# Order of ScalarE's work in the first two pairs of tiles of a Strassen-style FFN kernel

## The diff under test

The load and the add of T1 go ahead of those of T3. ScalarE negates B22 before it rounds B12 and B22; it takes the first exponentials before the high part of `lora_b`, and rounds T3 after its negation and after the first `mid`. T1 is rounded and the mixing weights of the third pair of tiles are placed after T2's negation. In the second pair the copy of P1 and the high part of A22 come ahead of the wait for T4's add. The second transposition of `mid` goes to the bank of C12 (`pc`), behind the product A21 by B12 and the two adds out of `pa` and `pc`, in place of the bank `pd`. VectorE's order follows.

```diff
--- before.py
+++ after.py
@@ -266,8 +266,8 @@
             sp.dma_start(b_raw, base_t[2, :, :]).then_inc(b_in, 16)
             sp.dma_start(c_raw[:, :], base_t[1, :, :]).then_inc(c_in, 16)
             sp.dma_start(d_raw, base_t[3, :, :]).then_inc(d_in, 16)
+            sp.dma_start(w_raw[w_block(T1)], base_t[1, :, :]).then_inc(t1_in, 16)
             sp.dma_start(w_raw[w_block(T3)], base_t[1, :, :]).then_inc(t3_in, 16)
-            sp.dma_start(w_raw[w_block(T1)], base_t[1, :, :]).then_inc(t1_in, 16)
             sp.dma_start(lb_raw[:, :], lora_b.rearrange("e r d -> (e r) d")).then_inc(lb_in, 16)
 
             def mixing_bias(t, m):
@@ -394,12 +394,12 @@
                     nc.gpsimd.tensor_tensor(o, o, u2[:, :], ALU.add).then_inc(done, 1)
 
             def first_pair():
+                pool.wait_ge(t1_in, 16)
+                pool.wait_ge(neg_b11_set, WP)
+                add_to(T1, 0, t1_made)
                 pool.wait_ge(t3_in, 16)
                 pool.wait_ge(neg_b22_set, WP)
                 add_to(T3, 1, t3_made)
-                pool.wait_ge(t1_in, 16)
-                pool.wait_ge(neg_b11_set, WP)
-                add_to(T1, 0, t1_made)
                 pool.wait_ge(w_lo_set[B11], WP)
                 pool.wait_ge(neg_t3_set, WP)
                 add_to(T2, 0, t2_made)
@@ -536,10 +536,10 @@
                                           skip_group_check=True)
                 return mm
 
-            def transpose_mid(t):
+            def transpose_mid(t, to=pd):
 
                 pe.wait_ge(route_step, ROUTE * t + ROUTE)
-                nc.tensor.transpose(pd[:, 0:P], mid[:, :], ident[:, :]).then_inc(mid_tr, 1)
+                nc.tensor.transpose(to[:, 0:P], mid[:, :], ident[:, :]).then_inc(mid_tr, 1)
 
             def wait_mid(t):
                 pe.wait_ge(mid_hi_ready, t + 1)
@@ -612,16 +612,17 @@
                 wait_mid(0)
                 plain_up_base(0, pa)
                 up(1, pc, False, plain_up)
-                transpose_mid(1)
                 for j in range(HALF):
                     mix_chunk(1, 3, j)
-                wait_mid(1)
                 for j in range(HALF):
                     mm = plain(*a21, *b12, pd, j, True)
                 mm.then_inc(a21_mm, 1)
+                pe.wait_ge(plain_out, 2)
+                transpose_mid(1, pc)
                 for j in range(HALF):
                     mm = plain(*a22, *b22, pd, j, False)
                 mm.then_inc(p4_mm, 1)
+                wait_mid(1)
                 plain_up_base(0, pb)
                 up(1, pd, False, plain_up)
 
@@ -797,12 +798,12 @@
                 act.wait_ge(route_step, ROUTE * t + 2)
                 nc.scalar.activation(exps[:, :], logits[:, :], ACT.Exp, bias=neg_max[:, :]).then_inc(exps_ready, 1)
 
-            def split_mid(t, up_done, count):
+            def split_mid(t, up_done, count, of=pd):
                 act.wait_ge(mid_tr, t + 1)
                 if up_done is not None:
 
                     act.wait_ge(up_done, count)
-                nc.scalar.activation(mid_hi[:, :], pd[:, 0:P], ACT.Copy).then_inc(mid_hi_ready, 1)
+                nc.scalar.activation(mid_hi[:, :], of[:, 0:P], ACT.Copy).then_inc(mid_hi_ready, 1)
 
             def keep_p1(p):
                 act.wait_ge(p1_mm, p + 1)
@@ -824,52 +825,55 @@
                 act.wait_ge(b_in, 16)
                 for n in range(WP):
                     take_hi(B21, n)
+                act.wait_ge(d_in, 16)
+                negate(B22, 1, neg_b22_set)
                 act.wait_ge(c_in, 16)
                 for n in range(WP):
                     nc.scalar.activation(w_hi[w_piece(T4, n)], c_raw[half_block(n)], ACT.Copy).then_inc(b12_hi_set, 1)
-                act.wait_ge(d_in, 16)
                 for n in range(WP):
                     take_hi(B22, n)
-                negate(B22, 1, neg_b22_set)
                 for m in range(2):
                     place_mix(1, m)
+                exponents(0)
                 act.wait_ge(lb_in, 16)
                 nc.scalar.activation(lb_hi[:, :], lb_raw[:, :], ACT.Copy).then_inc(lb_hi_set, 1)
-                exponents(0)
                 act.wait_ge(t3_made, 16)
-                for n in range(WP):
-                    take_hi(T3, n)
                 act.wait_ge(t1_made, 16)
                 negate(T3, 0, neg_t3_set)
                 exponents(1)
                 act.wait_ge(bias_out, 16)
                 split_mid(0, None, 0)
                 for n in range(WP):
+                    take_hi(T3, n)
+                split_high(A11, 1, y_ready, 6)
+                split_mid(1, plain_up, 2, pc)
+                act.wait_ge(t2_made, 16)
+                negate(T2, 1, neg_t2_set)
+                split_high(A12, 1, y_ready, 8)
+                for n in range(WP):
                     take_hi(T1, n)
-                split_high(A11, 1, y_ready, 6)
-                split_mid(1, plain_up, 2)
-                split_high(A12, 1, y_ready, 8)
                 for m in range(2):
                     place_mix(2, m)
-                act.wait_ge(t2_made, 16)
-                negate(T2, 1, neg_t2_set)
                 split_high(S3, 1, s3_set, 1)
                 for n in range(WP):
                     take_hi(T2, n)
 
             def body(p, k):
-                split_high(S2, p, s2_set, p)
                 if second(p):
+                    keep_p1(p)
+                    split_high(A22, p, y_ready, 4 * p + 4)
+                    split_high(S2, p, s2_set, p)
                     act.wait_ge(t4_made, 16)
-                split_high(S1, p, s1_set, p)
-                if second(p):
+                    split_high(S1, p, s1_set, p)
                     act.wait_ge(a21_mm, 1)
                     for n in range(WP):
                         take_hi(T4, n)
                 else:
+                    split_high(S2, p, s2_set, p)
+                    split_high(S1, p, s1_set, p)
                     split_mid(2 * p - 1, up12_mm, p - 1)
-                keep_p1(p)
-                split_high(A22, p, y_ready, 4 * p + 4)
+                    keep_p1(p)
+                    split_high(A22, p, y_ready, 4 * p + 4)
                 split_high(S4, p, s4_set, p)
                 exponents(2 * p)
                 if not last(p):
@@ -1033,9 +1037,9 @@
                                         gate[:, :].unsqueeze(2).broadcast_to([P, E, R]),
                                         ALU.mult).then_inc(route_step, 1)
 
-            def split_mid(t):
+            def split_mid(t, of=pd):
                 dve.wait_ge(mid_hi_ready, t + 1)
-                nc.vector.tensor_tensor(mid_lo[:, :], pd[:, 0:P], mid_hi[:, :].bitcast(f32),
+                nc.vector.tensor_tensor(mid_lo[:, :], of[:, 0:P], mid_hi[:, :].bitcast(f32),
                                         ALU.subtract).then_inc(mid_lo_ready, 1)
 
             def add_into(k, s, half, src, done):
@@ -1137,12 +1141,12 @@
                 dve.wait_ge(plain_up, 2)
                 dve.wait_ge(res_in[0][0], 16)
                 add_into(0, 0, 0, pa[:, BASE], plain_out)
-                split_mid(1)
                 add_into(0, 0, 1, pc[:, :], plain_out)
+                add_bias(1, 3)
                 dve.wait_ge(neg_t3_set, WP)
                 for n in range(WP):
                     take_lo(T3, n)
-                add_bias(1, 3)
+                split_mid(1, pc)
                 split_low(A12, 1)
                 for m in range(2):
                     scale_mix(2, m, scaled)
```

## What the kernel has to compute

```python
def moe_lora(x, base_W, router_W, lora_A, lora_B):        # L0_ffn
    base = jnp.einsum('bsd,od->bso', x, base_W)
    logits = jnp.einsum('bsd,ed->bse', x, router_W)
    probs = jax.nn.softmax(logits, axis=-1)
    top_vals, top_idx = jax.lax.top_k(probs, 2)
    rw = top_vals / jnp.sum(top_vals, axis=-1, keepdims=True)
    w_dense = jnp.sum(jax.nn.one_hot(top_idx, 8) * rw[..., None], axis=-2)
    mid = jnp.einsum('bsd,edr->bser', x, lora_A) * w_dense[..., None]
    return base + jnp.einsum('bser,erd->bsd', mid, lora_B) * 2

def cond(x, embedding, ...):                              # L0_cond
    att = softmax(gelu(gelu(embedding @ W0 + b0) @ W1 + b1) @ W2 + b2)
    agg_w = jnp.einsum('bk,koi->boi', att, weight[..., 0])
    return jnp.einsum('boi,bih->boh', agg_w, x) + (att @ bias_k)[:, :, None]

out = x + moe_lora(cond(x, cond_128, ...), base_W, router_W, lora_A, lora_B)
# x 128x64x1024 float32, base_W 1024x1024, 8 experts of rank 16
```

## The kernel as it stood

| what | value |
|---|---|
| median of 3 runs | 977.23 us (976.99 to 978.82) |
| the profiled execution's own time | 977.48 us |
| its span | 975.7 us |
| PE busy | 952.4 us, 98% |
| DVE busy | 748.8 us, 77% |
| ACT busy | 239.1 us, 25% |
| POOL busy | 304.9 us, 31% |
| longest chain, by engine | PE 93%, DMA 2%, DVE 2%, ACT 2% |

### One profiled run, no edit

The page is one execution under the profiler, slowest core; times in us unless marked ns, Lnnn a source line. Parts: engine busy times, 40 slices in busy tenths (PEclk is TensorE's granted clock), DMA queues, the critical chain, the costliest instruction groups (busy, mean ns, idle before and its releaser), DMA issues.

```text
span 975.7 us, 17914 instructions
## 1 busy us (share of the span) xinstructions
PE 952.4 (98%) x5747; PEld 879.4 (90%) x5747; DVE 748.8 (77%) x1650; ACT 239.1 (25%) x545; POOL 304.9 (31%) x235
## 2 busy tenths in 40 slices
PE   8869999999999999999999999999999999999998
PEld 6758999999999999999999999999999999999996
DVE  5687877777887777787777787777787777787774
ACT  5632222222222222222222222221222221222210
POOL 3123223333213333213333213333313333312331
PEclk9979999999999999999999999999999999999999
DMA  9782434233433233433333433323433323433311
GB/s 364 191 224 78 133 94 131 88 108 122 134 104 117 95 109 113 134 109 112 100 104 113 134 109 111 110 94 113 134 111 109 112 92 113 134 113 108 132 43 48
DMA packets 46833, 117.03 MB, mean 120 GB/s; under 512 B 20448, under 2 KB 20576, under 8 KB 45536
## 3 DMA queue, kind: packets, MB, share of 16 engines
q1 hardware_dynamic: 45968, 112.59, 34.9%
q0 software_dynamic: 576, 4.19, 2.2%
q10 hardware_dynamic: 272, 0.03, 0.0%
HBM read 79.01 MB, written 33.59 MB: 115 GB/s over the span
## 4 chain that ended last, share of the span: by engine, by line
PE 93%; DMA 2%; DVE 2%; ACT 2%; issue 1%; POOL 0%; POOLq 0%; DVEq 0%; ACTq 0%
PE pc L497 17%; PE pb L508 13%; PE pa L508 13%; PE y_ps L469 11%; PE pb L511 10%; PE pa L511 9%; PE pd L497 9%; PE pc L552 5%; PE pd L552 4%; DMA w_raw<-neg 2%; PE pd L542 1%; ACT neg L741 1%; ACT w_hi L735 0%; DVE out_sb L1043 0%; PE pb L428 0%
## 5 line engine op out<-in xcount | busy, mean ns | idle before, releaser
L394 POOL TENSOR_TENSOR out_sb<-out_sb,u 128x512 f32<-128x512 f32 x93 | 132.2, 1453 | 208.6 <-DVE u L1078 208.6
L469 PE MATMUL y_ps<-mix_w,x_sb 128*128 128x128 f32 x1024 | 195.6, 276 | 0.0
L469 PEld LDWEIGHTS y_ps<-mix_w,x_sb 128*128 128x128 f32 x1024 | 169.0, 191 | 12.0 <-issue 0.5
L364 POOL TENSOR_TENSOR ya<-ya 128x512 f32<-128x512 f32 x31 | 41.3, 1332 | 395.7 <-DVE ya L983 395.7
L983 DVE TENSOR_TENSOR ya<-y_ps,bias_sb 128x512 f32<-128x512 f32 x128 | 87.7, 685 | 37.2 <-PE y_ps L469 33.4
L508 PE MATMUL pa<-w_hi,a_hi 128*128 128x376 f32 x248 | 98.3, 396 | 9.6 <-ACT p L813 9.6
L497 PE MATMUL pc<-w_hi,s_hi 128*128 128x512 f32 x248 | 102.4, 413 | 0.0
L497 PE MATMUL pc<-w_hi,s_lo 128*128 128x512 f32 x248 | 97.5, 393 | 0.0
L497 PE MATMUL pc<-w_lo,s_hi 128*128 128x512 f32 x248 | 96.9, 391 | 0.0
L805 ACT ACTIVATE mid_hi<-pd 128x128 fp32r<-128x128 f32 x64 | 17.7, 277 | 283.9 <-PE pd L542 283.9
L798 ACT ACTIVATE exps<-logits,neg_max 128x8 f32<-128x8 f32 x64 | 19.2, 301 | 262.1 <-DVE neg_max L1000 262.1
(11 more groups left out here) (214 smaller groups left out, 2528.8 us busy)
## 6 DMA issues: line engine op xcount, KB each, us to landing
x_sb<-in_x SPq DMA_DIRECT2D x64, 512.0 KB, 3.8
out_sb<-in_x SPq DMA_DIRECT2D x64, 512.0 KB, 4.3
out<-out_sb SPq DMA_DIRECT2D x64, 512.0 KB, 2.7
w_raw<-in_base_t SPq DMA_DIRECT2D x5, 1024.0 KB, 14.0
w_raw<-neg POOLq DMA_DIRECT2D x4, 1024.0 KB, 8.4
bias_sb<-bias_rows SPq DMA_DIRECT2D x62, 64.0 KB, 4.8
c_raw<-in_base_t SPq DMA_DIRECT2D x1, 1024.0 KB, 12.2
w_raw<-in_side SPq DMA_DIRECT2D x1, 544.0 KB, 8.9
```

The lines of the kernel that those rows point to most:

```text
L364: nc.gpsimd.tensor_tensor(y_block(0, 1), y_block(0, 1), y_block(0, 0), ALU.subtract).then_inc(s3_set, 1)
L394: nc.gpsimd.tensor_tensor(o, o, u2[:, :], ALU.add).then_inc(done, 1)
L469: mm = nc.tensor.matmul(y_ps[q % 2][:, j * P:(j + 1) * P], x_sb[m][:, c * P:(c + 1) * P], mix_w[m][:, :], start=True, stop=True)
```

## Expected

The prediction took TensorE as what the kernel runs on, idle twice behind ScalarE's waits for accumulating DMAs. 18.4 - 2.4 - 2.6 - 2 - 2 = 9.4 us won, 977.2 to 967.8 us, range 962.5 to 972.5 us.

## Timing with the edit

About level: a run takes 0.35% less time than it did.

The changed kernel takes 974.46 us (median of 10, 972.65 to 977.19) against 977.9 us (976.99 to 979.11) before: a ratio of 0.9965, 95% interval 0.9953 to 0.9976. It is faster by 3.4 us, where 9.4 us was forecast. Executions of one kernel lie some microseconds apart, so medians are compared, and the profile of each kernel is one execution. The profiled execution took 975.49 us, its span is 973.7 us, 2.0 us shorter than before.

A forecast was written before the change was run, and what follows sets the result against it.

The forecast's parts named there:

- the two waits that were to go: TensorE idle 4.7 us before the first tile's up-projection (split of mid) and 9.6 us before A12 (copy of P1).
- four terms for what would stay: Taken off 18.4 us: 2.4 us first wait, 2.6 us its clock loss, 2 us T2's add, 2 us VectorE.
- All that could be won, 18.4 us: TensorE's two idle stretches and the low clock after each: 4.7 + 9.6 + 2.6 + 1.5 us.
- 5.0 us that stay in the first stretch: Before the up-projection: second add lands only some 2 us sooner; half the wait, 2.4 us, and 2.6 us clock loss stay.
- 2 us of waiting because T2's add comes ahead of the mixing weights: The new order puts T2's add ahead of placing the next mixing weights; estimated 2 us of waiting there.
- The copy of P1 no longer waits for T4, so 9.6 us of waiting and 1.5 us of clock go: Before the A12 product: TensorE's 9.6 us wait and the 1.5 us clock loss after it vanish.
- 2 us for VectorE: VectorE, busy 8.84 of 9.70 us while TensorE stood still; TensorE, sooner, meets its bias adds and u2: 2 us.

## Review

### Why the prediction was wrong

The kernel did get faster, and the two waits that were to go are gone or nearly so. The size was not as forecast: 9.4 us were forecast, 3.4 us measured (977.9 to 974.46 us), outside the range of 962.5 to 972.5 us. The forecast took all that PE lost in two idle stretches, before the up-projection of the first tile and before the product A12, and took off four terms for what would stay.

- **All that could be won, 18.4 us: right.** Read from finer stretches it is 14.3 us of waits and 4.3 us of low clock behind them.
- **5.0 us that stay in the first stretch (2.4 us of waiting, 2.6 us of clock): right in size, wrong in cause, so partly luck.** The forecast had T3's add land only 2 us sooner and PE wait for `mid`. The negation behind that add started 2.9 us sooner (40.96 for 43.82 us), and PE did not wait for `mid` at all. It waited 3.3 us for a bias add, whose 64 KB loads landed after 19.3 us in place of 9.1 us, in a stretch where T1's and T3's adds now ran beside them; with the low clock behind it, 4.7 us. Putting the bias loads first did not mend it: when they were asked for first in SyncE's queue, the time rose to 978.34 us, x and T3's add came late (T3's add took 18.1 us in place of 14.0 us), and the DMA engines moved 102 GB/s from 24 to 28 us in place of 335 GB/s.
- **2 us of waiting because T2's add comes ahead of the mixing weights: near in size, wrong in cause.** PE waited 1.7 us for the weights and 1.0 us for P1. But T2's add, 7.5 us long, had landed by 51.0 us. What delayed the weights was VectorE's multiply for them, which took 2.16 us in place of 0.69 us beside a sum of GpSimd, 1.5 us of the 1.7 us:

```profile
59.18 0.51 ACT L755 COPY mix_w<-summed 64x64 f32<-64x64 f32 x2 [1.66 <-DVE summed L917]
```

- **The copy of P1 no longer waits for T4, so 9.6 us of waiting and 1.5 us of clock go: right** at that place, where 1.0 us of waiting and no low clock were left.
- **2 us for VectorE: the step that failed.** PE waited 2.5 + 0.3 us for bias adds and 2.2 us for `u2`, and the clock fell behind two of these waits for another 3.4 us: 8.4 us. The forecast had seen that VectorE's work does not shrink, but took it for something that PE would only brush against.

The main cause of the small gain is VectorE: freeing the copy of P1 frees PE, and PE then meets VectorE, whose work in this stretch takes 20.9 us even without a pause. The end of the kernel follows `u2`, the sum of the copied P1 and the bank `pd`, which frees that bank for PE: in all eight profiles the span ends 886.6 to 888.5 us after VectorE starts to add it. And `u2` comes when VectorE, in order, has done what stands in front of it:

| kernel | low part of S3 | `u2` | between | idle in it |
|---|---|---|---|---|
| before | 62.48 us | 88.08 us | 25.6 us | 1.8 us |
| the copy of P1 moved alone | 63.18 us | 86.92 us | 23.7 us | 0.2 us |
| after | 62.06 us | 85.88 us | 23.8 us | 2.8 us |
| after, residual loads held until T4's add has landed | 62.94 us | 83.81 us | 20.9 us | none |

Moving the copy of P1 alone in the kernel before took away the idle time that VectorE had behind ScalarE and PE, and no more. It took 975.84 us, ratio 0.9975 (0.9966 to 0.9985): of the 10.4 us won at P1 (9.6 + 1.5 - 0.7 us that stayed) 4.4 us came back as waits for VectorE and 3.4 us as the low clock behind them, and 2.5 us came off the end. That is also most of what the whole change gives.

The new front then took 2.5 us out of VectorE's work: the low part of T2 takes 2.4 us in place of 4.9 us, as GpSimd's three sums no longer run beside it. But 2.2 us of this were lost again ahead of S1's low part, which waits for ScalarE to round S1, and that waits for T4's add, as S1's high part goes into the buffer from which the add reads. The add was issued 6.8 us sooner (55.66 for 62.48 us) and landed at the same time, 70.7 us, as it took 15.0 us beside the residual loads and the first store, where it had taken 8.3 us; the forecast did not ask when T4's add would land once P1 was free of it. With nothing changed but that the residual loads, and the store queued behind them, were held back until T4's add had landed, the add took 6.9 us, S1 was rounded by 67 us in place of 71 us, and the kernel took 971.13 us, ratio 0.993 (0.9918 to 0.9943), twice the gain of the change.

So of the 8.4 us that VectorE cost, some 3.3 us hung on T4's add. The other 5.1 us stayed with the loads held back (1.25 + 2.2 us of waits and 1.7 us of clock), where VectorE works without a pause: they come from its work itself. Of the 3.3 us a part may be the clock: the two profiled executions differ by 2.0 us, and the three faster executions with the loads held back had a mean clock of 1.000, which none of the changed kernel had (0.993 to 0.998).

The Trainium skill, "DMA: Bandwidth & Descriptors", section "Queues, rings and completion order", says that each DMA engine takes turns between the queues that have work, a packet at a time. The trace agrees as far as it goes: GpSimd's add, issued at 55.7 us, and the first store, issued by SyncE at 53.7 us, landed at about the same time (70.7 and 70.8 us), so neither was served whole before the other.

What stays open: VectorE's order was changed so that S1's low part came later, and its way to `u2` shrank from 23.8 to 21.0 us in the profile, but the median was 974.92 us, as with the change. In that profile the clock behind the front's wait was at half speed for 6.3 us and lost 3.1 us, where 1.4 us had been lost; whether the median hides the gain in this way is not shown. With this order and the residual loads held back it took 973.48 us, 2 us over those loads held alone. `u2` is at the same place in both profiles, and the 2 us go with the granted clock: 0.993 to 0.996 in all five executions with the new order, 1.000 in the three faster of five without it. Why the clock stays up in some executions is open. Nor is it settled why executions of the changed kernel lie 4.5 us apart where those of the kernel before lie 2.1 us apart; the transfers of the front, now overlapping, are the suspect, and that was only argued.

### What to carry to other kernels

When a wait of the busiest engine is removed, add up what the next engine in the chain has to do in the same stretch: here VectorE needs 20.9 us without a pause from S3's low part to `u2`, and of some 11 us taken away at P1 only 2.5 us came through. A transfer's duration holds only for its neighbours in time: issued sooner, it may meet others and land no sooner, as T4's add did at 70.7 us. Here holding back a load that nobody needed yet (one wait, 3.3 us) was worth more than issuing the needed one early.

### What the runs showed of the hardware

An accumulating DMA of 1 MB from SBUF to SBUF took 6.9 us nearly alone, 8.3 us with the tail of other loads, 15.0 us beside 1.5 MB of loads and stores, and in the front, for T3, 14.0 to 19.9 us. With the two adds beside them, 64 KB of bias took 19.3 us in place of 9.1 us, and the 512 KB residual loads ahead of it in the queue 19.3 us in place of 9.2 us. With the bias at the head of the queue, where 332 of 407 packets from 24 to 28 us were under 512 bytes, the DMA engines were busy for 0.34 of the time.

In the changed kernel TensorE's granted clock was 1.00 after a wait of 1.0 us and after one of 1.7 us, and low (0.64, 0.57 and 0.53 over the next 3 to 4 us) after those of 3.3, 2.5 and 2.2 us. In the kernel before it stood at half speed, 0.50 over 4.40 us, after one of 4.7 us. So three waits of over 2 us in place of two long ones saved nothing of the clock: 4.9 us were lost against 4.3 us. But the length of the wait alone does not tell. With the bias loads first the clock stayed at 1.00 after waits of 2.7 and 2.2 us, and with the residual loads held back as well after two of 3.2 us.

One VectorE multiply of the mixing weights took 2.16 us, where it takes 0.69 us, beside a 1.60 us sum of GpSimd that started at the same time (56.27 us). The low part of T2 took 4.9 us in the kernel before, beside three sums of GpSimd, and 2.4 us after, without them. The Trainium skill, "SBUF — State Buffer", section "SBUF: two separate sides", says that the two engines share a pair of ports by an exclusive lock, also for a VectorE operation with two SBUF inputs against a GpSimd one that reads SBUF; the trace agrees with the multiply's 1.5 us of delay:

```profile
56.27 2.16 DVE L907 TENSOR_TENSOR scaled<-mix_i,att_rows 128x512 f32<-128x512 f32 x1
```

```profile
56.27 1.60 POOL L374 TENSOR_TENSOR s<-ya 128x512 f32<-128x512 f32 x1
```
